# First block's weights and the masked logits made inside the sweep, before the path attention's chunk loop

## The diff under test

The first block's weights of both groups move into `sweep`. They get places of their own in the upper halves of the first tiles of turned probabilities (`probT[r][0]`), whose lower halves hold the sweep's products. VectorE makes `bdh_first[1]`, GpSimd the other three, as soon as the last step has written `seen`. The masked own logits are no longer written by VectorE at the end: ScalarE writes them pair of tokens by pair of tokens as the pairs' matmuls finish, one activation for each token with the mask as bias. ScalarE runs one exponential at the start of the sweep. TensorE gets idle matmuls (`stay_awake`, 512 columns each): two before each group's matmuls of the last step and one at the end of the sweep.

```diff
+def blocks_of(eng, keep, src, dst, k):
...
 def sweep(nc, keep):
...
-        lg_ready = m.sem("lg_ready")
+        masked, table_loaded = m.sb("masked", [P, C]), m.sb("table_loaded", [P, 1])
+        masks_ready, lg_made = m.sem("masks_ready"), m.sem("lg_made")
...
-                for g in range(NG):
-
-                    vec.wait_ge(logits_done[g], C // 2)
-                    nc.vector.scalar_tensor_tensor(keep["lg"][g][:].rearrange("p (c i) -> p i c", i=C), last(keep["after"][:], NCH),
-                                                   -1e30, ps_l[g][:], ALU.mult, ALU.add).then_inc(lg_ready, 1)
+                vec.wait_ge(seen_ready[1], C)
+                blocks_of(nc.vector, keep, seen[1][:, C:2 * C, :], keep["bdh_first"][1], 0)
 
             @block.scalar
             def _(act):
+                def own_logits(pair, g):
+
+                    act.wait_ge(logits_done[g], pair + 1)
+                    for j in (C - 2 - 2 * pair, C - 1 - 2 * pair):
+                        ins = nc.scalar.activation(keep["lg"][g][:].rearrange("p (c i) -> p i c", i=C)[:, j, :], ps_l[g][:, j, :],
+                                                   ACT.Identity, bias=masked[:, j:j + 1])
+                    ins.then_inc(lg_made, 1)
+
+                act.wait_ge(masks_ready, 1)
+                nc.scalar.activation(table_loaded[:], masked[:, 0:1], ACT.Exp)
+                for pair in range(C // 2 - 1):
+                    for g in range(NG):
+                        own_logits(pair, g)
                 for g in range(NG):
 
                     act.wait_ge(moved_ready[g], C - 1)
                     for k in range(2):
                         nc.scalar.copy(keep["z"][g][k][:].rearrange("p (c i) -> p i c", i=C), moved[g][:])\
                             .then_inc(keep["z_begun"], 1)
+                for g in range(NG):
+                    own_logits(C // 2 - 1, g)
 
             @block.gpsimd
             def _(pool):
+                nc.gpsimd.tensor_scalar(masked[:], keep["after"][:], -1e30, None, ALU.mult).then_inc(masks_ready, 1)
                 for s in range(C):
...
+                pool.wait_ge(seen_ready[0], C)
+                blocks_of(nc.gpsimd, keep, seen[0][:, C:2 * C, :], keep["bdh_first"][0], 0)
+                blocks_of(nc.gpsimd, keep, seen[0][:, 0:C, :], keep["bdq_first"][0], 0)
+                pool.wait_ge(seen_ready[1], C)
+                blocks_of(nc.gpsimd, keep, seen[1][:, 0:C, :], keep["bdq_first"][1], 0)
...
                     pe.wait_ge(met[g], 2 * pair + 2)
+                    if pair:
+                        pe.wait_ge(lg_made, NG * (pair - 1) + g + 1)
...
                     for g in range(NG):
+                        if s == C - 1:
+                            pe.wait_ge(kpart_ready[g], C - 1)
+                            stay_awake(nc, keep, ps_k[g][:].rearrange("p c n -> p (c n)"), 2)
                         dots(s, g)
...
                 for g in range(NG):
                     logits(C // 2 - 1, g)
+                stay_awake(nc, keep, ps_k[0][:].rearrange("p c n -> p (c n)"), 1)
 
 def path_attention(nc, keep):
...
+        block_q = lambda r, k: bdq[r][k % 2] if k else keep["bdq_first"][r]
+        block_h = lambda r, k: bdh[r][k % 2] if k else keep["bdh_first"][r]
...
-                for r, k in bd_blocks[1:]:
-                    if k >= 2:
+                for r, k in bd_blocks[NG:]:
+                    if k >= 3:
 
                         pool.wait_ge(s_done, scores_through(pos[r, (k - 2) * BCH + BCH - 1]))
...
-                    if n == 0:
-                        pe.wait_ge(first_ready, 2)
-                    elif i % BCH == 0:
-                        pe.wait_ge(bd_ready, 2 * bd_blocks.index((r, i // BCH)))
+                    if i and i % BCH == 0:
+                        pe.wait_ge(bd_ready, 2 * (bd_blocks.index((r, i // BCH)) - NG + 1))
...
-                blocks_of(nc.vector, seen[0][:, C:2 * C, :], bdh[0][0], 0).then_inc(first_ready, 1)
-                blocks_of(nc.vector, seen[0][:, 0:C, :], bdq[0][0], 0).then_inc(first_ready, 1)
                 for pair in range(0, END, NG):
...
             flat = lambda r, k: keep["probT"][r][k][:].rearrange("p a b c -> p (a b c)")
...
+            first = lambda r, k: flat(r, 0)[:, 2 * C * NCH + k * BCH * HALF:2 * C * NCH + (k + 1) * BCH * HALF]\
+                .rearrange("p (c f) -> p c f", f=HALF)
+            keep["bdh_first"], keep["bdq_first"] = ([first(r, k) for r in range(NG)] for k in range(2))
```

More of the change, by code:

```diff
@@ L542 @@
 QH = 4
+def blocks_of(eng, keep, src, dst, k):
+    return eng.tensor_tensor(
+        dst[:].rearrange("p c (h d) -> p c h d", d=HD),
+        src[:, :, k * BCH:(k + 1) * BCH].rearrange("p d c -> p c d").unsqueeze(2).broadcast_to([P, BCH, HH8, C]),
+        keep["same8"][:].rearrange("p (h d) -> p h d", d=HD).unsqueeze(1).broadcast_to([P, BCH, HH8, HD]), ALU.mult)
 def sweep(nc, keep):
@@ L707, in path_attention @@
         ps_z = [m.ps(f"z{r}", [P, 512]) for r in range(2)]
-        first_ready = m.sem("first_ready")
         bd_ready, z_done, z_copied, s_done, max_done, exp_done, t_done, pv_done = (m.sem(n) for n in (
@@ L763, in copy_turned @@
                 .then_inc(t_copied[n % 2], 1)
[L765 to L770, removed]
         with nc.Block() as block:
@@ L788, in extract_copied @@
                         .then_inc(own_steps, 1)
-                for r, k in bd_blocks[1:]:
-                    if k >= 2:
+                for r, k in bd_blocks[NG:]:
+                    if k >= 3:
                         pool.wait_ge(s_done, scores_through(pos[r, (k - 2) * BCH + BCH - 1]))
-                    blocks_of(nc.gpsimd, seen[r][:, C:2 * C, :], bdh[r][k % 2], k).then_inc(bd_ready, 1)
-                    blocks_of(nc.gpsimd, seen[r][:, 0:C, :], bdq[r][k % 2], k).then_inc(bd_ready, 1)
+                    blocks_of(nc.gpsimd, keep, seen[r][:, C:2 * C, :], block_h(r, k), k).then_inc(bd_ready, 1)
+                    blocks_of(nc.gpsimd, keep, seen[r][:, 0:C, :], block_q(r, k), k).then_inc(bd_ready, 1)
                     for n in pool_rounds_behind.get((r, k), ()):
@@ L826, in scores @@
                         for rows in (lower, upper):
-                            ins = nc.tensor.matmul(ps_z[n % 2][rows, 0:C * i], bdh[r][i // BCH % 2][rows, i % BCH, :], now[rows, :],
+                            ins = nc.tensor.matmul(ps_z[n % 2][rows, 0:C * i], block_h(r, i // BCH)[rows, i % BCH, :], now[rows, :],
                                                    start=True, stop=True)
@@ L834, in scores @@
                         for rows, heads in ((upper, lower), (lower, upper)):
-                            ins = nc.tensor.matmul(ps_s[n % 3][rows, 0:C * i], bdq[r][i // BCH % 2][heads, i % BCH, :], now[heads, :],
+                            ins = nc.tensor.matmul(ps_s[n % 3][rows, 0:C * i], block_q(r, i // BCH)[heads, i % BCH, :], now[heads, :],
                                                    start=True, stop=True)
```

## What the kernel has to compute

```python
strict = idx[:, None] > idx[None, :]
incl = idx[:, None] >= idx[None, :]
Mw = jnp.where(strict, jnp.einsum('bhtd,bhsd->bhts', wh, wh) * bh[..., None], 0.0)
rhs = jnp.where(strict, jnp.einsum('bhtd,bhjd->bhtj', wh, kh) * bh[..., None], 0.0)
Bmat = jax.scipy.linalg.solve_triangular(Mw + jnp.eye(t, dtype=Mw.dtype), rhs, lower=True)
qk = jnp.einsum('bhid,bhjd->bhij', qh, kh)
qw = jnp.where(incl, jnp.einsum('bhid,bhtd->bhit', qh, wh), 0.0)
logits = (qk - jnp.einsum('bhit,bhtj->bhij', qw, Bmat)) * SCALE
logits = jnp.where(incl, logits, -1e+30)
p = jax.nn.softmax(logits, axis=-1)
o = jnp.einsum('bhij,bhjd->bhid', p, vh)
```

## Where the time went without the edit

| what | value |
|---|---|
| time, median of 2 (lowest to highest) | 417.14 us (416.98 to 417.3) |
| the profiled execution's own time | 417.88 us |
| span of the profiled core (slowest of eight, 412.1 to 416.1) | 416.1 us |
| PE busy | 355.0 us (85%) |
| DVE busy | 327.5 us (79%) |
| ACT busy | 189.4 us (46%) |
| POOL busy | 161.2 us (39%) |
| mean granted TensorE clock of that core | 0.940 |

### One profiled run, no edit

How to read it: one execution, slowest core, us unless ns; L and a number is a source line. 1 busy time by engine, 2 the same in 40 slices (tenths; PEclk the granted TensorE clock), 3 DMA queues, 4 the chain that set the end, 5 groups by cost and what they waited for, 6 DMA issues and landing times. The chain is left out here.

```text
span 416.1 us, 7981 instructions; the slowest of 8 cores (412.1 to 416.1 us)
## 1 busy us (share of the span) xinstructions
PE 355.0 (85%) x2852; PEld 199.5 (48%) x2852; DVE 327.5 (79%) x765; ACT 189.4 (46%) x546; POOL 161.2 (39%) x195
## 2 busy tenths in 40 slices
PE   2695877775699999999999999978879989998876
PEld 1233444342566556655555555434535345555533
DVE  3886599998887979988887788698666667867494
ACT  1277000003377778878876783032112466565121
POOL 6992356671479978775350480010010000000000
PEclk9999599998855999999999999989998899999999
DMA  7920000000000000000000000000000000000000
GB/s 180 294 107 0 3 0 0 0 2 0 1 2 2 3 3 2 3 2 2 4 3 2 2 2 2 0 3 0 0 0 2 0 0 2 0 2 1 2 0 13
DMA packets 3754, 6.69 MB, mean 16 GB/s; under 512 B 1611, under 2 KB 2635, under 8 KB 3499
## 3 DMA queue, kind: packets, MB, share of 16 engines
q1 hardware_dynamic: 3603, 5.92, 4.8%
q0 software_dynamic: 112, 0.26, 0.4%
HBM read 6.05 MB, written 0.13 MB: 15 GB/s over the span
## 5 line engine op out<-in xcount | busy, mean ns | idle before, releaser
L835 PE MATMUL path_s<-keep_z,path_bdq 64*64 64x8 f32 (+62 forms) x504 | 76.3, 418 | 1.0 <-ACT keep_prob L912 1.0
L827 PE MATMUL path_z<-keep_z,path_bdh 64*64 64x8 f32 (+61 forms) x496 | 71.1, 411 | 3.8 <-DVE path_bdq L767 3.8
L762 DVE COPY keep_probT<-path_t 128x128 f32<-128x128 f32 (+3 forms) x128 | 56.4, 482 | 14.6 <-PE path_t L845 14.5
L912 ACT ACTIVATE keep_prob<-path_s,path_nmax 128x8 f32<-128x8 f32 (+42 forms) x128 | 61.0, 479 | 11.4 <-DVE path_nmax L934 10.0
L934 DVE TENSOR_REDUCE path_nmax<-path_s 128x1 f32<-128x8 f32 (+42 forms) x128 | 54.8, 428 | 4.4
L900 ACT COPY keep_z<-path_z 128x8 f32<-128x8 f32 (+61 forms) x124 | 43.9, 370 | 22.6 <-PE path_z L827 20.0
L845 PE MATMUL path_t<-keep_ident,keep_prob 128*128 128x128 f32 x320 | 52.8, 297 | 0.7 <-DVE keep_probT L762 0.7
L845 PEld LDWEIGHTS path_t<-keep_ident,keep_prob 128*128 128x128 f32 x320 | 35.1, 147 | 23.9 <-issue 13.8
L651 PE MATMUL sweep_v<-keep_probT,keep_same 128*128 128x512 f32 (+7 forms) x64 | 30.4, 606 | 17.1 <-DVE keep_probT L584 17.0
L827 PEld LDWEIGHTS path_z<-keep_z,path_bdh 64*64 64x64 f32 x496 | 30.4, 152 | 27.1 <-issue 15.1
L767 POOL TENSOR_TENSOR path_bdh<-keep_seen,keep_same 128x256 f32<-128x256 f32 x31 | 26.8, 864 | 36.8 <-PE path_s L835 27.0
(11 more groups left out here) (254 smaller groups left out, 665.9 us busy)
## 6 DMA issues: line engine op xcount, KB each, us to landing
keep_wqkvT<-in_wqkvT SPq DMA_DIRECT2D x1, 1536.0 KB
keep_wg<-in_wg SPq DMA_DIRECT2D x1, 704.0 KB
start_qkvb<-in_qkvb SPq DMA_DIRECT2D x1, 512.0 KB, 6.4
keep_b_v<-in_b_v SPq DMA_DIRECT2D x1, 512.0 KB
keep_woT<-in_woT SPq DMA_DIRECT2D x1, 512.0 KB
start_wmod<-in_wmod SPq DMA_DIRECT2D x2, 192.0 KB, 6.4
start_wmod<-in_wmod SPq DMA_DIRECT2D x1, 384.0 KB, 7.5
keep_wd<-in_wd SPq DMA_DIRECT2D x1, 352.0 KB
```

The lines of the kernel that those rows point to most:

```text
L762: nc.vector.tensor_copy(probT[r][kb % 2][:, 0:j, i % BCH, :], ps_t[n % 2][:, 0:j * P].rearrange("p (j f) -> p j f", f=P))\
L827: ins = nc.tensor.matmul(ps_z[n % 2][rows, 0:C * i], bdh[r][i // BCH % 2][rows, i % BCH, :], now[rows, :], start=True, stop=True)
L835: ins = nc.tensor.matmul(ps_s[n % 3][rows, 0:C * i], bdq[r][i // BCH % 2][heads, i % BCH, :], now[heads, :], start=True, stop=True)
L912: nc.scalar.activation(prob[r][i % BCH][:, 0:size(i)], ps_s[n % 3][:, 0:size(i)], ACT.Exp, bias=nmax[:, col:col + 1], accum_out=rsum[:, co ...
```

## Expected

A serial border between sweep and chunk loop, and TensorE at half clock behind it, were taken to bound the kernel: 4.3 us (border) + 3.3 us (clock) = 7.6 us saved, giving 409.5 us, range 406.5 to 413.2.

## Measured

The kernel now needs 0.73% less time.

| what | before | after |
|---|---|---|
| time, median (lowest to highest) | 417.32 us (416.86 to 419.51) | 414.83 us (412.32 to 415.85) |
| ratio after to before, 95% interval | | 0.9927 (0.9903 to 0.9951) |
| the profiled execution's own time | 417.88 us | 414.83 us |
| span of its slowest core (core 4 in both) | 416.1 us | 413.1 us |
| spans of its eight cores | 412.1 to 416.1 us | 407.1 to 413.1 us |

The kernel became 0.7% faster, some 3 us, where 7.6 were forecast; the time lies above the forecast range.

A forecast was written before the change was run, and what follows sets the result against it.

The forecast's parts named there:

- The border: Between the sweep's last subtraction and the chunk loop, with the last step's matmuls: about 4.3 us saved together.
- 3.5 for logits, builds and barrier: From VectorE's last subtraction to TensorE's loop start: 5.1 us shrink to 1.6, one build and a barrier, saving 3.5.
- 1.1 for VectorE's wait for the last step's matmuls: Sweep's last step: idle matmuls ahead bring full clock, halve the 3.40 us of matmuls, and VectorE's 1.10 us wait goes.
- 0.3 for GpSimd beside VectorE: At the border: GpSimd's builds beside VectorE may give back 0.3 us of the saving.
- The clock probably stays: Early chunk loop: begun without a gap, TensorE probably keeps clock 1.00, as when PE was busy only 2.65 of 5 us.
- Then bound by VectorE: Some 23 us of loop at full clock become bound by VectorE, busy 4.12 of 5 us there, 4.77 later: 3.3 us.
- The forecast's own rival: Early chunks' narrow matmuls lose the clock within the loop's first microseconds; only the border is saved: 412.8 us; no chance given.

## Afterwards

### Why the prediction was wrong

**The main cause.** The change gained what the border between sweep and loop gave up, 4.1 us in the mean of the cores and 4.3 on the slowest, and nothing that lasts behind it. From chunk 8 to chunk 24 the loop is held by GpSimd, which makes the block weights, rounds a later weight matrix and extracts outputs in one row, and by VectorE, which waits in its own order for that rounding at chunk 16: GpSimd ended it 14.2 to 14.5 us after chunk 8 on every core before and after the change, whatever the clock. From chunk 8 to chunk 24 the loop takes 29.0 us with TensorE's granted clock held at 1.00 (2.4 GHz) up to chunk 16, and 29.3 at 0.50 (1.2 GHz), or 31 where a small step of VectorE meets GpSimd's work. With the rounding of the second and third matrix moved four chunks later the same stretch took 25.9 us with the clock held, and 26.2 to 28.0 without. In the kernel before, that move alone brought chunks 16 to 24 from 16.8 to 14.6 us in the mean and made the whole 0.3% faster.

**The border: right in its sum.** The prediction took 4.3 us from it: 3.5 for logits, builds and barrier, 1.1 for VectorE's wait for the last step's matmuls, less 0.3 for GpSimd beside VectorE; 4.3 is what the slowest core measured. The last step's matmuls went from 3.40 to 1.98 us and the wait is gone. From VectorE's last subtraction to TensorE's first matmul of the loop 1.6 us are left of 5.1, as forecast. VectorE's last subtraction grew from 1.22 to 1.67 us beside GpSimd's builds, and its own build shrank from 1.22 to 0.60; what ends last ahead of the barrier is not that build, which the forecast put there, but GpSimd's last one (1.21 us, to 105.98) and the last idle matmul (to 105.93). Taking the idle matmuls out again lengthened the border by 1.4 us.

**"The clock probably stays": wrong on six of eight cores.** The step argued from a stretch of the sweep with a clock of 1.00 and TensorE busy 2.65 of 5 us. That stretch had matmuls of 384 to 512 columns; ahead of the fall the loop has scores and states of 8 to 32 and turnings of 128, and the clock fell 3 to 4 us into the loop though TensorE counted as busy nearly all the time. Only the first 8 chunks gained lastingly: 11.0 us before, 10.1 to 10.3 where the clock fell, 9.0 where it stayed. Without the idle matmuls they took 10.3 to 10.5; there too the loop began at 1.00.

**"Then bound by VectorE", 3.3 us: the step that failed.** The prediction took the loop at full clock to be bound by VectorE's busy share, 4.77 of 5 us in the stretch from 135 to 140 us; GpSimd's in the same stretch, which it passed over, is 4.92. The clock is worth 3 us between chunk 8 and 16 (13.8 to 10.7), but VectorE's next step there needs GpSimd's last step of the first matrix, and on each core that held the clock it waited 2.5 us for it. With the clock held on all eight cores by idle matmuls, chunks 8 to 24 took 29.0 us; with the rounding moved as well, 25.9, and the wait was gone. A cheaper hold, one idle matmul of 128 columns for each of five chunks, kept the clock on seven of eight cores and left the time where it was: 0.9926 of the kernel before (0.9893 to 0.9959) against 0.9927.

**What the sum did not have.** A small step of VectorE fell on GpSimd's work on three of the eight cores and took 1.90 us instead of 0.17 to 0.32, one of them the slowest; it started at 133.54 us with a build of GpSimd and ended at 135.44, as GpSimd's next step ended at 135.41. The Trainium skill's page "SBUF — State Buffer", section "Who interferes with whom", says that VectorE in a mode that uses both of its port pairs, which a tensor_scalar can enter, contends with GpSimd: whoever issues first holds the shared pair for the whole instruction, and the other is blocked. The 1.90 us agree with being blocked, through two instructions of GpSimd; that this step was in such a mode no row shows. Such steps met GpSimd before the change too, on three other cores (loop to chunk 24 41.9 us there, 40.3 on the others). And the store of the output landed 2.9 us after its issue on the slowest core instead of 1.8, which lengthened the end of the span by 0.9 us.

**The sum as measured, slowest core:** -4.3 (border), +0.8 (loop up to chunk 24: the collision more than the gain of the first chunks), +0.4 (behind the loop), +0.9 (end), and -0.8 that lies ahead of the sweep, which the change doesn't touch: -3.0, against a forecast of -7.6. The forecast's own rival, a clock that falls within the first microseconds so that only the border is saved, had 412.8 us and described six of the eight cores. In the profiled executions the mean core gained 3.6 us (413.8 to 410.2; its loop up to chunk 24 went from 40.9 to 39.9, and 1.9 us were lost again behind the loop) and the slowest 3.0: after the change the cores differ more (407.1 to 413.1 us, before 412.1 to 416.1), and the time is that of the slowest.

**What stays open.** How much the idle matmuls give the whole time: without them the border was longer, but four executions of another session took 413.1 to 414.4 us against a median of 414.8 with them. Why two cores kept the clock and six did not, behind the same gaps in TensorE's work, no run shows.

### What to carry to other kernels

An engine that arrives just as its releaser ends shows no wait, and still it is bound: before a stretch is priced by a faster engine, look at what the next engine in order needs at its end, and when that is ready (here 137.14 and 137.17 us). Look at the other cores too: three of them listed a wait of 1.1 to 1.2 us at this step in the kernel before. Work that an engine does in passing, as VectorE's rounding steps here, ties the loop to another engine's row; moved four chunks later, it brought chunk 24 forward by 2.4 us in the mean; holding the clock on seven cores brought it forward by 1.2 there. On eight cores the slowest counts, so a gain that comes on two of them is none.

### What the runs showed of the hardware

The clock fell from 1.00 to 0.50 with no gap in TensorE's work beyond 0.41 us: in the stretch from 110 to 115 us of the changed kernel TensorE was busy 5.00 of 5 us, with matmuls of 128 columns and fewer, and the mean clock was 0.55. One idle matmul of 128 columns for each of five chunks of both groups kept it at 1.00 on seven of eight cores, for 0.6 us in the first 8 chunks (9.0 to 9.6); two of 256 columns kept it on all eight, but cost 4.5 us.

A load of program code can meet the last store. In the kernel before, an instruction packet of 8 KB came 0.09 to 0.12 us ahead of the store's issue or up to 0.15 behind it, and the store's packets ended 1.4 us after the issue. In the changed kernel that packet came 0.9 to 1.4 us after the issue, among the store's own packets, and these ended 1.9 to 2.4 us after it. So it was on all eight cores of either kernel. That the packet is what makes the store later is read from these times; no run moved the packet alone.
